# x loaded already transposed, output sums split between ScalarE and GpSimd, new order of work

**Profiler page.** How to read it: one execution, slowest core, us unless ns; L and a number is a source line. 1 busy time by engine, 2 the same in 40 slices (tenths; PEclk the granted TensorE clock), 3 DMA queues, 4 the chain that set the end, 5 groups by cost and what they waited for, 6 DMA issues and landing times.

```text
span 415.0 us, 12941 instructions
## 1 busy us (share of the span) xinstructions
PE 397.9 (96%) x4330; PEld 344.5 (83%) x4330; DVE 376.1 (91%) x889; ACT 333.2 (80%) x691; POOL 273.9 (66%) x429
## 2 busy tenths in 40 slices
PE   8898899999999999999999999999999999998993
PEld 4566799888988898888988999888988999886772
DVE  6968989999999999999999999999999999987677
ACT  2468888888888888888888888888888888888841
POOL 5684788888886666776666666776666666733311
PEclk9999999999999999999999999999999999999999
DMA  8676678887676656666766466666666556554001
GB/s 273 191 163 158 164 165 213 213 213 191 164 185 160 145 129 159 166 167 150 173 147 144 102 162 165 168 168 164 159 145 144 143 134 152 143 142 99 28 28 51
DMA packets 131938, 63.59 MB, mean 153 GB/s; under 512 B 39808, under 2 KB 131296, under 8 KB 131872
## 3 DMA queue, kind: packets, MB, share of 16 engines
q1 hardware_dynamic: 130576, 61.08, 59.5%
q10 hardware_dynamic: 1296, 1.68, 1.2%
HBM read 35.04 MB, written 24.81 MB: 144 GB/s over the span
## 4 chain that ended last, share of the span: by engine, by line
PE 87%; DVE 6%; issue 2%; ACT 2%; POOL 2%; DMA 1%; DVEq 0%; POOLq 0%; ACTq 0%
PE M L1143 20%; PE M L1155 13%; PE psO L1102 12%; PE M L1134 10%; PE psS L1083 9%; PE psA L1114 8%; PE M L1191 6%; PE M L1185 2%; PE psA L1127 2%; PE psA L1128 2%; PE psA L1121 2%; DVE nm L871 1%; DMA X<-in_x 1%; DVE st L879 1%; ACT ph L582 1%
## 5 line engine op out<-in xcount | busy, mean ns | idle before, releaser
L862 DVE TENSOR_TENSOR pl<-psS,ph 128x512 f16<-128x512 f32 x192 | 120.9, 643 | 19.2 <-ACT psS L584 17.7
L582 ACT ACTIVATE ph<-psS,sscale 128x512 f16<-128x512 f32 x192 | 123.8, 645 | 2.4 <-PE psS L1083 2.3
L584 ACT ACTIVATE psS<-psS,sscale 128x512 f32<-128x512 f32 x192 | 118.5, 617 | 0.0
L871 DVE TENSOR_REDUCE nm<-psA 128x8 f32<-128x616 f32 x126 | 97.8, 776 | 4.6 <-PE psA L1114 3.7
L499 POOL TENSOR_TENSOR kbd<-kth,headmask 128x616 f16<-128x616 f16 x64 | 76.6, 1218 | 2.7 <-ACT kth L569 2.5
L1102 PE MATMUL psO<-vh,ph 128*128 128x34 f16 (+1 forms) x704 | 73.2, 178 | 1.7 <-DVE pl L862 1.6
L1102 PE MATMUL psO<-vh,pl 128*128 128x34 f16 (+1 forms) x704 | 72.7, 177 | 0.0
L1102 PE MATMUL psO<-vl,ph 128*128 128x34 f16 (+1 forms) x704 | 72.6, 177 | 0.0
L481 POOL TENSOR_TENSOR vm<-vf,vmask 128x336 f32<-128x336 f32 x32 | 24.3, 759 | 70.9 <-ACT vf L606 70.5
L1102 PEld LDWEIGHTS psO<-vh,ph 128*128 128x128 f16 x704 | 61.0, 96 | 5.8 <-DVE pl L862 2.6
L1083 PE MATMUL psS<-qst,kst 128*128 128x256 f16 x352 | 63.9, 271 | 0.0
(11 more groups left out here) (139 smaller groups left out, 806.5 us busy)
## 6 DMA issues: line engine op xcount, KB each, us to landing
qst<-qt_scratch SPq DMA_DIRECT2D x32, 288.0 KB, 3.5
X<-in_x SPq DMA_DIRECT2D x32, 256.0 KB, 4.5
qt_scratch<-qh SPq DMA_DIRECT2D x64, 128.0 KB, 2.4
out<-ost SPq DMA_DIRECT2D x32, 256.0 KB, 3.1
qst<-qt_scratch SPq DMA_DIRECT2D x32, 240.0 KB, 4.4
qt_scratch<-ql SPq DMA_DIRECT2D x32, 128.0 KB, 2.6
zc<-in_zz SPq DMA_DIRECT2D x32, 90.0 KB, 4.2
qst<-mh SPq DMA_DIRECT2D x32, 88.0 KB, 2.7
```

The source lines that it names most:

```text
L582: nc.scalar.activation(ph[:, e, 0:n, :], src, ACT.Exp, scale=sscale[:, 0:1])
L584: nc.scalar.activation(src, src, ACT.Exp, scale=sscale[:, 0:1]).then_inc(ph_ready, 1)
L862: nc.vector.tensor_tensor(pl[:, e, 0:n, :], psS[e][:, 0:n * S].rearrange("p (n q) -> p n q", n=n), ph[:, e, 0:n, :], ALU.subtract).then_in ...
L871: nc.vector.tensor_reduce(nm[:, t, 8 * h:8 * h + 8].rearrange("p (g h) -> p g h", g=2), src, AX.X, ALU.max, negate=True).then_inc(max_read ...
```

**Timings so far.**

| what | before |
|---|---|
| median of 3 runs | 417.22 us (417.2 to 418.64) |
| the profiled execution | 416.78 us, span 415.0 us |
| TensorE busy (PE) | 397.9 us, 96% |
| VectorE busy (DVE) | 376.1 us, 91% |
| ScalarE busy (ACT) | 333.2 us, 80% |
| GpSimd busy (POOL) | 273.9 us, 66% |
| bytes moved by DMA | 63.59 MB, 153 GB/s |
| granted TensorE clock | 0.999 |

**Task.**

```python
xn = layernorm(x)
Q = (xn @ Wq.T).reshape(B, 256, 16, 16)
K, V = split((ctx @ Wkv.T).reshape(B, 77, 2, 16, 16))
P = softmax(einsum('bqhd,bkhd->bhqk', Q, K) / 4)
y = x + einsum('bhqk,bkhd->bqhd', P, V).reshape(B, 256, 256) @ Wo.T
t = layernorm(y)
shared = square(relu(t @ Ws1)) @ Ws2
# routed experts count only where the top-2 weight, truncated, is 1:
prob = trunc(softmax(top2(t @ Wr)))
out = y + shared + sum_e prob_e * (square(relu(t @ W1_e)) @ W2_e)
```

**Patch.** The host passes a second copy of x, laid out transposed. For batches 3 to 31 it is loaded straight into `xT`, and GpSimd multiplies it by the rows' scales into `xnT`; the four transposes on TensorE and the bank copy on ScalarE are not there for these batches. In the transposed layout the scales run along the free axis, so the 256 scales go to DRAM by one DMA and come back by another, broadcast to 128 partitions. For this, the row statistics run one stage earlier (new stage w, five ahead of c; x itself is loaded six ahead).

The final sum is split: ScalarE scales the bank M0 into `ost`, GpSimd adds y. VectorE keeps the fused form for the last three batches. The residual sum writes y over x in place, and the buffers `yb` and GpSimd's copy of y back to X are gone. The order of the steps' lists changes on all engines, and the first step is written out, with the same operations in about the order they had. Bookkeeping increments (`stand_alone`) are dropped.

```diff
+            def load_xt(b):
+                sp.dma_start(xT[:, b.k % 3, :, :], xt_d[:, b.k, :, :]).then_inc(xt_in[b.k % 3], DMA)
+
+            def store_scales(b):
+                sp.wait_ge(rs_ready, b.at(1, 1) - FIRST_XT)
+                if b.k >= FIRST_XT + 2:
+                    sp.wait_ge(rs_in[b.par], scales_of(b) - DMA)
+                sp.dma_start(rs_d[b.par].rearrange("(p t) -> p t", p=P), rs1[:, b.par, :]).then_inc(rs_stored[b.par], DMA)
+
+            def load_scales(b):
+                sp.wait_ge(rs_stored[b.par], scales_of(b))
+                sp.wait_ge(xnT_ready, b.at(1, 1) - 2)
+                sp.dma_start(rsb[:, b.par, :], rs_d[b.par:b.par + 1, :].to_broadcast([P, S])).then_inc(rs_in[b.par], DMA)
...
+                if l.exists:
+                    load_scales(l)
+                if (w - 1).exists:
+                    store_scales(w - 1)
                     store_q(a, qh, 2)
                     sp.wait_ge(ql_ready, a.at(1, 1))
-                    stand_alone(sp)
                     store_q(a, ql, 1)
                 if m.exists:
+                nx = w + 1
+                if nx.exists:
+                    sp.wait_ge(x_in[nx.par], (nx - 2).at2(DMA))
+                    load_x(nx)
+                if a.exists:
+                    sp.wait_ge(v_done, (a - 2).at(1, 1))
+                    sp.dma_start(zc[:, a.par, :], zz_d[:, a.k, :]).then_inc(zc_in[a.par], DMA)
+                if g.exists:
+                    store_output(g)
+                if w.exists:
+                    sp.wait_ge(xnT_ready, (w - 3).at(1, 1))
+                    load_xt(w)
...
+            def row_scales(b):
+
+                pool.wait_ge(stats1, b.at(2, 2))
+                pool.wait_ge(scale1, (b - 1).at(2, 2))
+                nc.gpsimd.tensor_scalar(ve1[:, :], mv1[:, :, 1], EPS, 1.0, ALU.add, ALU.mult).then_inc(scale1, 1)
+                pool.wait_ge(scale1, b.at(2, 1))
+                if b.k >= FIRST_XT + 2:
+                    pool.wait_ge(rs_stored[b.par], scales_of(b) - DMA)
+                nc.gpsimd.tensor_tensor(rs1[:, b.par, :], ve1[:, :], mhalf[:, :], ALU.pow).then_inc(scale1, 1)
+                pool.wait_ge(scale1, b.at(2, 2))
+                pool.sem_inc(rs_ready, 1)
+
+            def scale_transposed(b):
+                pool.wait_ge(xt_in[b.k % 3], (b.k // 3) * DMA)
+                pool.wait_ge(rs_in[b.par], scales_of(b))
+                pool.wait_ge(q_done, (b - 1).at(1, 1))
+                halves = lambda t: t.rearrange("p k (t q) -> p k t q", t=2)
+                nc.gpsimd.tensor_tensor(halves(xnT[:, :, :]), halves(xT[:, b.k % 3, :, :]),
+                                        rsb[:, b.par, :].rearrange("p (q t) -> p t q", t=2).unsqueeze(1).to_broadcast([P, 2, 2, P]),
+                                        ALU.mult).then_inc(xnT_ready, 1)
...
-            def keep_y(f):
-                pool.wait_ge(y_ready, f.at(1, 1))
-                stand_alone(pool)
-                nc.gpsimd.tensor_copy(X[:, bass.ds(f.index() * 2, 2), :], yb[:, f.k % 4, :, :]).then_inc(y_kept, 1)
+            def outputs_added(g):
+                pool.wait_ge(outs_scaled, g.at(2, 2))
+                nc.gpsimd.tensor_tensor(ost[:, g.par, :, :], ost[:, g.par, :, :], X[:, g.index() * 2:g.index() * 2 + 2, :],
+                                        ALU.add).then_inc(out_ready, 2)
...
+
+            def step(w, l, a, m, c, d, f, g):
+                if l.exists:
+                    diagonal_keys(l)
+                if w.exists:
+                    row_scales(w)
                 if f.exists:
                     scale_y(f)
                 if l.exists:
-                    diagonal_keys(l)
-                    scale_x(l)
-                if f.exists:
-                    keep_y(f)
+                    scale_transposed(l)
                 if m.exists:
                     split_v(m)
+                if g.exists:
+                    outputs_added(g)
...
+            def outputs_scaled(g):
+                act.wait_ge(ffn_done, g.at(1, 1))
+                if (g - 2).exists:
+                    act.wait_ge(out_stored[g.par], (g - 2).at2(DMA))
+                act.wait_ge(scale2, g.at(3, 3))
+                for j in range(2):
+                    nc.scalar.activation(ost[:, g.par, j, :], M0[:, j * D:(j + 1) * D], ACT.Copy,
+                                         scale=rsq[:, g.index() * 2 + j:g.index() * 2 + j + 1]).then_inc(outs_scaled, 1)
...
+            def step(w, l, a, m, c, d, f, g):
+                if c.exists:
                     exps(c, 0)
-                if c.exists:
                     exps(c, 1)
                 if a.exists:
                     q_high(a)
+                if d.exists:
+                    outputs_copied(d, M0)
+                if c.exists:
+                    exps(c, 2)
                 if m.exists:
                     maxima_copied(m)
-                if d.exists:
-                    outputs_copied(d, M0)
-                if opening(c):
-                    later_keys(EARLY)
-                if c.exists:
-                    exps(c, 2)
+                if g.exists:
+                    outputs_scaled(g)
+                if c.exists:
                     exps(c, 3)
-                if opening(c):
-                    later_keys(EARLY + 1)
+                    exps(c, 4)
                 if f.exists:
                     y_copied(f)
                 if c.exists:
-                    exps(c, 4)
                     exps(c, 5)
-                if opening(c):
-                    later_keys(EARLY + 2)
                 if f.exists:
                     relu(f)
                     logits_copied(f)
...
             def residual(d, bank):
                 dve.wait_ge(attn_done, d.at(1, 1))
-                if (d - 4).exists:
-                    dve.wait_ge(y_kept, (d - 4).at(1, 1))
-                    stand_alone(dve)
-                nc.vector.tensor_tensor(yb[:, d.k % 4, :, :], bank[:, 0:2 * D].rearrange("p (j c) -> p j c", j=2),
+                nc.vector.tensor_tensor(X[:, bass.ds(d.index() * 2, 2), :], bank[:, 0:2 * D].rearrange("p (j c) -> p j c", j=2),
                                         X[:, bass.ds(d.index() * 2, 2), :], ALU.add).then_inc(y_ready, 1)
...
+            def step(w, l, a, m, c, d, f, g):
                 if d.exists:
                     reciprocals(d)
+                    outputs(d)
                 if m.exists:
                     maximum(m, 2)
-                if d.exists:
-                    outputs(d)
-                if g.exists:
-                    output_sums(g)
-                if opening(c):
+                if c.exists:
                     low_part(c, 0)
                 if m.exists:
                     maximum(m, 3)
-                if c.exists and not opening(c):
-                    low_part(c, 0)
                 if c.exists:
                     low_part(c, 1)
-                if l.exists:
-                    x_statistics(l)
                 if a.exists:
                     q_low(a)
-                if l.exists:
-                    x_moments(l)
+                if c.exists:
+                    low_part(c, 2)
+                if w.exists:
+                    x_statistics(w)
+                    x_moments(w)
                 if a.exists:
                     maximum(a, 0)
                 if c.exists:
-                    low_part(c, 2)
                     low_part(c, 3)
-                if opening(c):
-                    output_weights()
-                    centre(w1r, F + NE)
+                    low_part(c, 4)
+                if a.exists:
+                    maximum(a, 1)
                 if d.exists:
                     residual(d, M0)
-                if a.exists:
-                    maximum(a, 1)
-                if c.exists:
-                    low_part(c, 4)
+                if c.exists:
                     low_part(c, 5)
                 if d.exists:
                     y_statistics(d)
                     y_moments(d)
...
+            def step(w, l, a, m, c, d, f, g):
+                if c.exists:
+                    scores(c, 0)
+                    scores(c, 1)
...
                         pe.wait_ge(centred, 1)
-                    x_transposed(a)
-                if c.exists and not opening(c):
-                    scores(c, 0)
-                if g.exists:
-                    second_product(g)
+                    queries(a)
                 if m.exists:
                     pe.wait_ge(max_ready, m.at(4, 3))
                     maxima_scores(m, 3)
-                if c.exists and not opening(c):
-                    scores(c, 1)
-                if a.exists:
-                    queries(a)
+                if d.exists:
+                    if g.exists:
+                        pe.wait_ge(hT_ready, g.at(1, 1))
+                    elif f.exists:
+                        pe.wait_ge(y_ready, f.at(1, 1))
+                    if opening(d):
+
+                        pe.wait_ge(k32_ready, 2 * LATE)
```

(177 more changed lines are left out.)

99 lines of the change are left out of this document (28 added, 71 removed).

**Estimate beforehand.** TensorE was taken to set the pace (87% of the chain, no idle time from 140 to 240 us). 417.2 us less 12.5 for dropped transposes plus about 1.3 for waits on ScalarE gave 406 us, range 398 to 416.

**After the run.** New time over old: 1.260, so slower.

The changed kernel takes 525.95 us (median of 4 runs, 524.7 to 528.1), against 417.21 us before: the ratio is 1.260, with a 95% interval of 1.255 to 1.265. It is 108.7 us slower, where 406 us was forecast. The profiled execution has a span of 522.9 us.

What follows compares the result with a forecast made beforehand.

Steps and rivals of the forecast that it cites:

- the others should be able to follow: Middle stretch: VectorE, ScalarE and GpSimd, busy 94.8, 86.1 and 67.0 of 100 us, keep up with TensorE's shorter list.
- 0.43 us for the four transposes of a batch: TensorE, line 1134: 96 transposes hold about 41.5 us of the chain, 0.43 us each time four blocks are transposed.
- the forecast 12.5: TensorE: dropping 29 of the 96 transposes of x, y and attention output saves 12.5 us, all on the end-setting path.
- The rival that the prediction named: TensorE's projection waits each step for ScalarE's scaled copies: 0.70 us for 0.43, about 425 us; slower by over 0.5%: 0.09.
- Asked for steps ahead, so that should not show: DMA, share 0.62: second x copy and broadcast scales add about 384 KB to some 2 MB a batch, without visible cost.

**Why the prediction was wrong.**

**The main cause is the order in SyncE's queue.** The change gives the final sum to GpSimd, at the end of its step, and puts the output store that waits for it at the end of SyncE's list, in front of the next step's loads of keys, queries and scales and the store of the row maxima that TensorE needs. SyncE stood 162.8 us for that sum, TensorE 71.4 us for the maxima, and up to 418 us every second step took 18.9 to 19.7 us in place of 11.44. Storing the sum one batch later, so that it is long ready, brought the kernel from 525.95 to 452.08 us, 73.9 of the 108.7 us lost, with every operation and byte the same. Giving the sums back to VectorE, with the store in its new place, brought 66.5 us.

**The step that failed** is the sentence that "the others should be able to follow", by which TensorE would go on setting the pace. It went by each engine's busy share, and all these shares were indeed free (GpSimd 57%, DMA 0.66 in the middle stretch). It left out SyncE, which computes nothing and shows no busy time, but whose list of issues and waits is in order. The diff moved two of its waits, for the output sum and for the split keys, to where something urgent stands behind them. The profile before had a sign (us in total, times, longest):
```profile
SPq L273 <- DVE ost L924: 59.9, 29, 9.8
```
SyncE stood 59.9 us for the output sum there too. As the store was placed then it did no harm: TensorE was busy for all 300 us from 60 to 360 us.

**The transposes were sized right.** The prediction took 0.43 us for the four transposes of a batch. Four transposes that nothing reads, added to the changed kernel with the output store later and the key stores earlier, made its step 11.88 us for 11.44, so 0.44 us. The whole kernel lost 10.0 us by them.

**The gain per step was still half of the forecast, even with the queue free.** The prediction put all of the 0.43 us on the path that sets the end. TensorE's step was 11.66 us before (final products at 201.62, 213.28 and 224.94 us) and 11.44 once the output store was a batch later, so 0.22 us shorter: that would be 6.4 us in 29 steps for the forecast 12.5. The chain of the kernel before, and then of the changed one with the output store a batch later, show what the same products take in the new order (start, us until the next piece, products):
```profile
201.79 0.86 PE M L1191 x4
...
204.86 0.22 PE psA L1121 x2
...
211.20 0.30 PE psA L1127 x2
...
212.06 0.31 PE M L1185 x2
...
212.79 0.44 PE M L1134 x4
```
```profile
203.71 0.33 PE psA L1209 x2
204.04 0.98 PE M L1279 x4
...
210.47 0.39 PE psA L1215 x2
...
211.14 0.22 PE M L1273 x2
```
The transposes of the maxima (L1121, then L1209) went from 0.22 to 0.33, the final product (L1191, L1279) from 0.86 to 0.98, the first product of the values (L1127, L1215) from 0.30 to 0.39, and the transposes of the hidden rows (L1185, L1273) from 0.31 to 0.22: 0.23 us more, so that the 0.44 of the dropped transposes (L1134) became 0.21 less. These are distances to the next piece: the two transposes of the maxima themselves last 0.38 and 0.39 us on the two timelines. That the neighbours in the order make the difference is argued from the records, not tried.

**The rival that the prediction named did not happen.** It was that the projection would wait for ScalarE's scaled copies. None of TensorE's longest waits names them. The slower outcome came by another road, and at 526 us, not at the rival's 425.

**"Asked for steps ahead, so that should not show"**, which the prediction said of the second copy of x and of the scales, failed for the scales. Without the scales' trips from batch 5 on, and with all else in place, 56 us came back in one run. The trip is a link in the same loop: the request stands behind the output store, and the sum behind the scaling. The maxima also landed sooner, in 3.4 us for 5.6; how much is due to which is not shown. With the output store later and the key stores earlier, leaving out the first two trips brought another 8.2 us: in them the scales were stored at 31.73 us and used from 42.64, with VectorE and TensorE standing behind GpSimd. For the bytes of x transposed no such loss was found: with 6.8 MB of them left out as well, 1.5 us came back, within the scatter of single runs.

**What else was lost.** The key stores had also moved behind the query stores and the maxima, so the next step's load of keys waited for them: 24.8 us over 8 waits in the kernel with the output store later. Putting them back was worth 15.2 us (452.08 to 436.84).

**What stays open.** With the output store later, the key stores earlier, no first two trips and 1 KB loads of x transposed the kernel takes 427.14 us. The time before less 6.4 would be about 411. Of the 16 us between, 10.7 lie in four steps, from 81.45 to 137.91 us, which take 13.2 to 15.1 us each in place of 11.44; where the rest lies is open. In these steps keys are stored, as they were in the kernel before in steps of 11.66. There SyncE's issues alone take about 10.5 us of a step (19 transfers from 100.40 to 113.44 us in the kernel with only the stores moved, added up), for 7.3 us before (16 transfers from 70.31 to 80.13 us), so that any wait may push the rest. Single issues also became long: in the kernel of 427.14 us the output store at 99.82 us took 3.85 us to issue, where the one before took 0.44. Whether the list, or the DMA engines that are busy for 0.82 to 0.97 there, sets these steps, no run shows.

The Trainium skill's page "DMA: Bandwidth & Descriptors", section "Issuing engines are not separate DMA queues", says that initiating DMAs from several engines "will only save the time on the sequencer it takes to initiate the DMA, which is usually small relative to the DMA itself". One issue was small here too, mostly 0.38 to 0.59 us, against 2.2 to 6.5 us from issue to landing. What cost 73.9 us was not the time to issue but a wait in the issuing engine's list, with urgent transfers behind it. No run here issued them from a second engine.

**What to carry to other kernels.**

The engine that issues DMAs has a list in order like any other: for each wait in it, ask what stands behind it and when that is needed, above all when a diff moves the wait's producer to the end of another engine's list. A store that only frees a buffer may go a step later, as the output store did here for 73.9 us. A value that goes out to DRAM and comes back needs its whole trip as lead, at the start of the kernel too.

**What the runs showed of the hardware.**

After a stand of 4.90 us TensorE's eight query products took 3.62 us against 1.89 in the next step. The granted clock was 0.50 from 225.7 to 231.0 us and 1.00 from 232.47 to 243.91, the two levels of 1.2 and 2.4 GHz; its mean was 0.87 from 160 to 260 us, where the kernel before had 1.00 from 140 to 240. So a stand cost 7.77 us in all, over half as much again as the wait that the profile names. The Trainium skill's page "TensorE: Matmul & The Clock Gate", section "What's actually happening", says that the slow clock is the default and that activity lifts it; the trace agrees, with 0.50 behind the stand and 1.00 in the busy step after it.

The scales' trip is 1 KB out and 128 KB back. From issue to landing the store took 6.5 us at the median and the load 4.0 us, in a kernel whose loads of 256 KB of x landed in 5.0 and 3.2 us: a small store took no less time than a large load. The transfers issued right behind it were slow too: the query stores landed in 5.8 and 5.9 us and the maxima in 5.6, against 3.4 each in the run without the trips and 2.4, 2.6 and 2.7 in the kernel before. The run without the trips is a single one.
